# Three small moves in the interleaved order of a two-layer attention kernel: masks, statistics and the stream copy

**Profile.** How to read it: one execution, slowest core, us unless ns; L and a number is a source line. 1 busy time by engine, 2 the same in 40 slices (tenths; PEclk the granted TensorE clock), 3 DMA queues, 4 the chain that set the end, 5 groups by cost and what they waited for, 6 DMA issues and landing times.

```text
span 661.2 us, 14695 instructions
## 1 busy us (share of the span) xinstructions
PE 584.9 (88%) x5526; PEld 344.6 (52%) x5526; DVE 513.7 (78%) x919; ACT 369.7 (56%) x586; POOL 301.5 (46%) x254
## 2 busy tenths in 40 slices
PE   3667887899999999999999878887999999998994
PEld 2335655666766766667667547542324324454442
DVE  5886987988789788888888854888877786575783
ACT  0235353476566566674775673423575677635782
POOL 4455463655454545555663841432020011261786
PEclk9779998999999999999999999996799999999998
DMA  8303010010010101010010117070967336215441
GB/s 257 100 17 121 18 26 17 18 23 20 19 33 9 35 17 26 18 25 18 18 26 18 34 44 164 1 147 26 221 187 195 98 98 224 65 37 112 56 65 11
DMA packets 33298, 44.04 MB, mean 67 GB/s; under 512 B 9248, under 2 KB 24652, under 8 KB 32460
## 3 DMA queue, kind: packets, MB, share of 16 engines
q1 hardware_dynamic: 29260, 40.99, 23.8%
q0 software_dynamic: 3968, 2.12, 2.4%
HBM read 27.54 MB, written 8.41 MB: 54 GB/s over the span
## 4 chain that ended last, share of the span: by engine, by line
PE 51%; DVE 25%; issue 11%; POOL 5%; ACT 5%; DMA 2%; POOLq 0%; DVEq 0%; ACTq 0%
PE ps L1634 5%; PE ps L1601 5%; PE ps L1747 5%; PE ps L1610 3%; DVE ssum L1059 3%; DVE smx L1089 3%; PE ps L1833 3%; PE ps L1728 3%; POOL rnorm L659 2%; PE ps L1554 2%; DVE mneg L1291 2%; PE ps L1487 2%; PE ps L1854 2%; DVE region_b L1067 2%; PE ps L1502 2%
## 5 line engine op out<-in xcount | busy, mean ns | idle before, releaser
L659 POOL TENSOR_TENSOR rnorm<-ssum_c,neg_half 128x16 f32<-128x16 f32 x32 | 94.8, 2962 | 101.6 <-DVE ssum_c L1062 100.2
L667 POOL TENSOR_TENSOR region_r<-region_b,region_w 128x512 f32<-128x512 f32 x60 | 77.9, 1319 | 44.6 <-DVE region_b L1067 44.1
L1291 DVE TENSOR_REDUCE mneg<-ps 128x2 f32<-128x1024 f32 x64 | 77.1, 1219 | 16.1 <-PE ps L1728 16.0
L895 ACT ACTIVATE region_r<-ps 128x1024 f32<-128x1024 f32 x64 | 64.6, 1027 | 31.5 <-PE ps L1747 31.4
L788 ACT ACTIVATE region_w<-ps 128x1024 f32<-128x1024 f32 x32 | 32.8, 1026 | 55.9 <-PE ps L1488 55.9
L1487 PE MATMUL ps<-region_w,hT 128*128 128x512 f32 x64 | 37.8, 675 | 15.4 <-DVE region_b L1067 14.5
L764 ACT ACT_TABLE_LOAD x39 | 50.0, 1283 | 1.4 <-PEq L1980 0.7
L624 POOL TENSOR_TENSOR var_eps<-mv,eps 128x4 f32<-128x4 f32 x20 | 4.5, 223 | 96.0 <-DVE mv L1004 96.0
L751 POOL DMA_INDIRECT out<-region_r x24 | 38.4, 1600 | 21.5 <-DMA out<-xr 12.9
L1601 PE MATMUL ps<-region_w 128*114 128x512 f32 x96 | 45.6, 598 | 0.6 <-ACT region_w L805 0.6
L1067 DVE TENSOR_TENSOR region_b<-ps,rnorm 128x1024 f32<-128x1024 f32 x32 | 39.1, 1222 | 8.4 <-POOL rnorm L659 7.4
(11 more groups left out here) (287 smaller groups left out, 1421.2 us busy)
## 6 DMA issues: line engine op xcount, KB each, us to landing
region_w<-in_wx SPq DMA_DIRECT2D x16, 768.0 KB, 4.8
region_b<-region_w SPq DMA_DIRECT2D x56, 130.0 KB, 2.3
parts_dram<-region_b SPq DMA_DIRECT2D x6, 384.0 KB, 2.6
xs_dram<-region_w SPq DMA_DIRECT2D x1, 1548.0 KB, 7.1
region_w<-in_wqkv SPq DMA_DIRECT2D x2, 768.0 KB, 9.1
pts<-xs_dram SPq DMA_DIRECT2D x24, 64.0 KB, 2.0
region_w<-parts_dram SPq DMA_DIRECT2D x3, 384.0 KB, 6.7
region_b<-parts_dram SPq DMA_DIRECT2D x3, 384.0 KB, 7.5
```

The source lines that it names most:

```text
L659: g.tensor_tensor(rnorm[:, :], ssum_c[n % 2][:, :], neg_half[:, :], ALU.pow).then_inc(S["rnormed"], 1)
L667: g.tensor_tensor(dst, src, tab, ALU.mult).then_inc(S["rot_bb"], 1)
L895: act_(dst, bank(l1_bank[what, b, i], of=2), ACT.Exp).then_inc(T["ex"], 1)
L1291: d.tensor_reduce(mneg[b % 2][:, 2 * i:2 * i + 2], bank(l1_bank[what, b, i], of=2) .rearrange("p (q t) -> p q t", q=2), AX.X, ALU.max, neg ...
```

**Old kernel.**

| what | value |
|---|---|
| time, median of 3 runs | 662.52 us (661.95 to 663.44) |
| the profiled execution's own time, its span | 663.0 us, 661.2 us |
| TensorE (PE) busy | 584.9 us, 88% of the span |
| VectorE (DVE) busy | 513.7 us, 78% |
| ScalarE (ACT), GpSimd (POOL) busy | 369.7 us, 301.5 us |
| chain that ended last, by engine | PE 51%, DVE 25%, issue 11%, POOL 5%, ACT 5% |
| L1514, mask matmuls (128 in 32 turns): idle before them | 8.3 us, of it 8.1 until DVE L1102 (outputs' normalisation) |
| L1487, first query/key matmul (64 in 32 tiles): idle before them | 15.4 us, of it 14.5 until DVE L1067 (`normalise`) |
| L1054, upper half of the stream copy (8): idle before them | 8.9 us, until PE L1473 (stream transpose) |
| L1119, gated product on DVE (24): idle before them | 23.2 us, until ACT L839 (gelu) |

**Reference program.**

```python
def _layer(x, wqkv, qs, ksc, wo, lg, lb, w1, b1, w2, b2):
    h = shift_token(x)                       # half of the features move by one token
    q, k, v = jnp.split(h @ wqkv, 3, axis=-1)  # then to 8 heads
    q = l2norm(q) * qs
    k = l2norm(k) * ksc
    q, k = rotary_xpos(q, k)                 # q*cos*scale + rotate_half(q)*sin*scale
    o = local_attention(q, k, v)             # mask, softmax, windows of 64 and the one before
    x = x + o @ wo
    h = shift_token(x)
    h = (h - h.mean(-1)) / jnp.sqrt(h.var(-1) + 1e-05) * lg + lb
    a, g = jnp.split(h @ w1 + b1, 2, axis=-1)
    return x + (a * gelu(g)) @ w2 + b2
```

**Patch.** Three steps of the list change place within a turn. `masks(i+1)` moves from right behind `heads(i+1)` to behind the block's short piece (`shift`, `hnT` or `stream`). `ff_stats` at `t=1` moves from before `vals` to behind it. At `t=3` `rotsum(i+2)` moves ahead of `stream`. No instruction is added, taken away or changed.

```diff
@@ -357,19 +357,22 @@
                 yield from l1({27: "stat", 28: "apply"}.get(i))
                 if i == NTILES - 1:
                     yield from l1("stat", b=1)
-                if t == 1:
-                    yield from of(BLOCKS, ("ff_stats", k))
-                yield from of(NTILES, ("vals", i), ("heads", i + 1), ("masks", i + 1))
+                yield from of(NTILES, ("vals", i), ("heads", i + 1))
                 yield from behind_heads.get(i, ())
                 if t == 0:
                     yield from of(BLOCKS, ("shift", k))
+                if t == 1:
+                    yield from of(BLOCKS, ("ff_stats", k))
                 if t == 2:
                     yield from of(BLOCKS, ("hnT", k))
                 if t == 3:
+                    yield from of(NTILES, ("rotsum", i + 2))
                     yield from of(BLOCKS, ("stream", k + 3))
+                yield from of(NTILES, ("masks", i + 1))
                 yield from fronts.get(i, ())
                 yield from l1(*{28: ("pre",), 29: ("split", "load"), 30: ("wv",)}.get(i, ()))
-                yield from of(NTILES, ("rotsum", i + 2))
+                if t != 3:
+                    yield from of(NTILES, ("rotsum", i + 2))
                 if t == 1:
                     yield from of(BLOCKS, ("ff_rstd", k))
                 yield from of(NTILES, ("norm", i + 3))
```

**Estimate beforehand.** In the layer turns the chain of waits passes between TensorE and VectorE, with no work added. Terms of 4.8, 1.8 and zero sum to 6.6 us, taken as 6 us: 656.5 us, range 653.5 to 661.0.

**After the run.** Faster: a run takes 1.1% less time than it did.

| | before | after |
|---|---|---|
| time, median of 4 runs | 662.98 us (661.95 to 666.25) | 654.8 us (652.33 to 660.82) |
| ratio after / before, 95% interval | | 0.9891 (0.9846 to 0.9936) |
| the profiled execution's span | 661.2 us | 653.2 us |
| PE, DVE, ACT, POOL busy | 584.9, 513.7, 369.7, 301.5 us | 581.5, 514.4, 368.2, 307.9 us |
| chain that ended last: PE, DVE, issue | 51%, 25%, 11% | 72%, 11%, 5% |

The kernel is 8.2 us faster, the work is the same, and the chain now lies mostly on TensorE.

The account below looks back on a forecast made before the run.

Parts of the forecast that it names:

- The main cause: Turns with t=3: the rotation sum fills VectorE's 1.09 us wait before the stream copy; 0.8 us for each of six turns, 4.8 us.
- The masks: Short transposes or shifts fill the masks' waits of 0.21 us at t=2 and 0.17 us at t=0; counted 1.8 us.
- The statistics: At t=1, behind the output step: frees TensorE by 0.39 us, pushes VectorE's later work some 0.8 us into gelu's wait; counted zero.
- The way to the other side: Statistics at t=1 no longer hide, VectorE ends 0.8 us later in eight turns, gelu swallows t=3 gain: about 664.5 us.

**Why the prediction was right.**

The forecast was 656.5 us, faster, with a range of 653.5 to 661.0; the changed kernel took 654.8 us against 662.98.

**The main cause.** The largest part of the gain comes from the turns with t=3, where VectorE used to stand idle 1.09 us for TensorE's stream transpose while a rotation sum with ready inputs was queued behind the copy. With the sum ahead of the copy, and nothing else changed, the kernel took 658.69 us against 663.81, a ratio of 0.9918 (0.9888 to 0.9948), and in its trace, from turn 7 on, only the step from each t=3 turn to the next t=0 turn became shorter, by 0.94 to 1.19 us, five times, 5.0 us in all. The forecast was 4.8 us. It was made up as six times 0.8 us, so that the close agreement is in part luck; there are five clean cases of nearly 1.0 us, and the sixth, the first such turn, is lost in the start-up, where single turns differ by up to 3.3 us between traces. The size per turn was set as foreseen: the sum and the copy then end early enough that gelu, not VectorE's queue, is last, and a wait of 0.42 us for it is left before the gated product. One part the forecast did not name: the sum itself fell from 1.51 to 1.22 us, because it now runs ahead of GpSimd's base sum and not beside it. The balance is 1.09 + 0.29 - 0.42 = 0.96 us.

**The masks.** The forecast said that with the masks moved behind the block's short piece (the shift at t=0, the transposes of the normed rows at t=2), this piece fills the masks' waits of 0.21 us at t=2 and 0.17 us at t=0, and counted 1.8 us. With the masks moved alone the kernel took 659.46 us against 663.81, a ratio of 0.9934 (0.9908 to 0.9960). The steady turns gave 1.0 us at t=2 (five times 0.2), as said, and only 0.45 us at t=0, of which 0.2 us is left when the rest of the change is there too. So in the steady turns the term was too high (1.2 us for 1.8), and over all turns too low (2.7 us), because it was read from steady turns alone. One turn, the first of the last block, gave 1.50 us by itself: there another normalisation stands ahead of the outputs' step, the masks waited 1.17 us, and ScalarE's fetch of the shifted rows delayed the next transposes by 0.47 us. Filling the one wait removed the other. The listing by line had it in plain sight: 8.3 us idle over all masks is more than the steady turns' waits add up to (0.39 + 0.21 + 0.17 us per block is 6.2 us in eight blocks).

**The statistics.** For their move behind the output step at t=1 the forecast counted zero, since the wait that VectorE loses before the gated product is one that it gains before the output step. So it was: with them moved alone the kernel took 663.59 us against 663.81, a ratio of 0.9987 (0.9960 to 1.0014). VectorE got a wait of 0.72 us before the output step and lost one of 0.88 us before the gated product, which kept its place to 0.01 us behind the output step of the turn before. One clause was wrong: it said that the move frees TensorE by the masks' 0.39 us. The masks did start earlier, but the up projection behind them then waited 0.36 us for ScalarE's copy of the transposed heads, whose bank it takes over. The gain ended one instruction further on.

**The rest of the sum.** The reordered turns are worth 7.7 us in the changed kernel's trace (5.0 + 1.0 + 0.2 + 1.5, and 0.1 in the start-up turns). Outside them it began 2.6 us later and ended 2.9 us sooner. The reordering reaches neither stretch directly, and that the two nearly cancel is luck. The start stays unexplained. Of the end 2.3 us lie at the start of the experts' loop, where TensorE waited 2.54 us for a DMA in the old trace and 1.75 us in the new, and its granted clock then fell to the lower level (0.66 over five microseconds) in the old one alone. So the forecast 6.6 us, taken down to 6, was 1 to 2 us short of the 7.7 us. The one odd turn that the forecast missed (1.5 us) is more than the difference to 6.6, and the steady masks, 0.6 us under their term, took part of it back.

**The way to the other side**, statistics that no longer hide and a t=3 gain swallowed by gelu, did not come: the first was paid for by the 0.88 us wait, and gelu took back 0.42 us of some 1.4 us (1.09 us of idle time and 0.29 us of the sum).

Without the statistics' move, the sum and the masks together took 651.94 us (4 runs, ratio 0.9853, interval 0.9782 to 0.9924). That this is lower than the full change's 654.8 us is not shown to come from the statistics: the intervals overlap, and in the steady turns the two traces agree to 0.04 us a block. The difference of 2.9 us between the medians is close to the 3.0 us between the two profiled executions, and that lies in the front and the tail. Whether the order of the turns decides where in those stretches TensorE's clock falls, or chance does, stays open.

**What to carry to other kernels.**

When one list of steps orders every engine, look for an instruction that waits on another engine with ready work queued behind it on its own; the swap is worth the wait less what the next instruction must then wait for (here 1.09 - 0.42 us, and 0.29 us more because the moved instruction no longer ran beside another engine's). Filling an idle gap with work that must be done anyway pays nothing if the same work was already hidden in another gap: the statistics only traded a wait of 0.88 us for one of 0.72 us. And price a move from the group's total idle time as well as from a typical turn, since a single odd turn may hold a fifth of the gain.

**What the runs showed of the hardware.**

VectorE and GpSimd held each other up, in either direction, where both worked on tensors in SBUF, but not in every pair. In the kernel before, the rotation sum, whose two inputs are in SBUF, took 1.51 us in four of the t=3 turns and 1.75 us in a fifth, when GpSimd's base sum (the residual rows plus a bias, 1.27 us) was under way at its start; in all other turns it took 1.20 to 1.23 us. With the masks alone moved it started sooner under the base sum and took 2.02 us. In all of them it ended 1.07 to 1.09 us behind the base sum's end (229.03 + 1.51 = 230.54 against 228.19 + 1.27 = 229.46; 228.70 + 2.02 = 230.72 against 229.65). After the change it ran ahead of the base sum and took 1.22 us.

In return, with the statistics moved, all of GpSimd's four-column addition of epsilon but its end falls under the rotation sum. The two rows are of the kernel before and of the kernel after:

```profile
205.75 0.29 POOL L624 TENSOR_TENSOR var_eps<-mv,eps 128x4 f32<-128x4 f32 x1
205.84 1.07 POOL L627 TENSOR_TENSOR var_eps<-mv,eps 128x4 f32<-128x4 f32 x1
```

Where it meets no rotation sum it takes about 0.20 us. In the kernel before it began 0.23 us before the rotation sum's end (204.76 + 1.22 = 205.98) and ended at 206.04; in the kernel after it began 0.18 us behind the sum's start and ended at 206.91, against the sum's end at 205.66 + 1.19 = 206.85. Either time it ended 0.06 us behind the sum. It cost nothing, since VectorE uses what is computed from it at 211.13.

The Trainium skill, page "SBUF — State Buffer", section "SBUF: two separate sides", says that a VectorE operation with two SBUF inputs and a GpSimd operation that reads SBUF share a port pair under a lock, and that whoever starts second is blocked for the whole of the other's instruction. The addition and the rotation sum behind the base sum agree with it, as their ends follow the other's end. One pair does not: GpSimd's power of the squared lengths (`rnorm`, 2.90 us, input in SBUF) was under way from 202.89 to 205.79 us in the kernel before when the rotation sum started at 204.76, and the sum took its usual 1.22 us. A base sum that started 0.18 us before the rotation sum's end took 1.29 us, hardly more than its 1.27. What makes the difference, no run here shows.

Runs of one kernel spread by over 1%, and the mean granted clock roughly goes along: the changed kernel took 652.33 us at 0.977, 654.54 us at 0.961, 655.06 us at 0.965 and 660.82 us at 0.956. In single traces the stretches ahead of turn 0 and behind turn 31 moved by up to 2.6 and 4.0 us, half as much as the whole effect, while the steady turns repeated to 0.02 us. The turns, not the totals, told these parts apart.
